# Context attention: context rows turned in 32x32 blocks on VectorE, scores contracted by row groups, one loop step per sequence

## The diff under test

The context rows are no longer transposed by TensorE. VectorE transposes them in 32x32 blocks from the loaded rows to `kT`, so that partition group a (32 partitions) holds one block b of 32 features of the 361 keys of its group. The queries are repeated on four partition groups (`q`, made by GpSimd; `qrep`), and the scores of key group a are summed over the four feature blocks b in a bank of their own, by matmuls that contract 32 rows. The loop has one step a sequence. The two maxima take two banks each. The last four loads put nine rows into each partition group; the rest of chunk 12 is cleared once by GpSimd.

```diff
-    plan = WHOLE_PLAN
-    R = 3
-    ITEMS = NB * R
     UN = 4
-    PER = UN * R
+    PER = UN
+    QD, NQ = 32, 4
+    KQ = CTX // NQ
+    NC = 12
+    KP = NC * QD
+    LONE = KQ - (NC - 1) * QD
+    MAIN = (NC - 1) * D
...
-            e = psb("e", [S, D])
-            qT = [psb(f"qT{i}", [D, S]) for i in range(2)]
-            rows_in = [psb(f"rows{i}", [D, 12, D]) for i in range(UN)]
-            ctxT = [psb(f"ctxT{i}", [D, CTX]) for i in range(2)]
-            probs = [psb(f"probs{i}", [S, CTX]) for i in range(2)]
+            e, q = psb("e", [S, D]), psb("q", [S, NQ, NQ, QD])
+            qrep = [psb(f"qrep{i}", [D, NQ, S]) for i in range(2)]
+            rows_in = [psb(f"rows{i}", [D, NC, D]) for i in range(UN)]
+            kT = [psb(f"kT{i}", [D, NQ, KP]) for i in range(2)]
+            probs = [psb(f"probs{i}", [S, NC, D]) for i in range(2)]
...
-            sbank = psp.ps("sbank", (128, 3 * 512))
-            front = [psp.ps(f"front{i}") for i in range(2)]
+            sbank = psp.ps("sbank", (128, NQ * 512))
+            front, pT_bank, h_bank, y_bank = psp.ps("front"), ...
...
+            def score_pair(i):
+                return sbank[0:S, 1024 * i:1024 * (i + 1)].rearrange("p (b c) -> p b c", b=2)[:, :, 0:KQ]
 SyncE: two loads a sequence before, five after
+                    sync.dma_start(rows_in[slot][:, 0:NC - 1, :],
+                                   ctx_rows[bass.ds(n, 1), 0:MAIN, :].rearrange("a (p c) d -> (a p) c d", p=D))
+                    for a in range(NQ):
+                        lo = MAIN + LONE * a
+                        sync.dma_start(rows_in[slot][QD * a:QD * a + LONE, NC - 1, :],
+                                       ctx_rows[bass.ds(n, 1), lo:lo + LONE, :].rearrange("a p d -> (a p) d"))
 TensorE, one step a sequence (t; u = t - 1, y = t - 2, c = t + 1)
+                    if u.exists(NB):
+                        at_least(pe, exp_done, 3 * u.index() + 3)
+                        turn_probs(u, 0)
+                    if t.exists(NB):
+                        n, slot = t.index(), t.phase(2)
+                        at_least(pe, q_read, n + 1)
+                        at_least(pe, k_turned, n + 1)
+                        at_least(pe, exp_done, 3 * n)
+                        for b in range(NQ):
+                            for a in range(NQ):
+                                i = pe.matmul(sbank[0:S, 512 * a:512 * a + KQ], qrep[slot][quad(a), b, :],
+                                              kT[slot][quad(a), b, 0:KQ], start=(b == 0), stop=(b == NQ - 1))
+                                if b == NQ - 1:
+                                    i.then_inc(s_ready[a // 2], 1)
+                    if u.exists(NB):
+                        values(u, 0, (u.phase(2) * 3) % 2)
+                        turn_probs(u, 1)
+                    if c.exists(NB):
+                        at_least(pe, q_made, n + 1)
...
+                        for b in range(NQ):
+                            pe.transpose(front[:, b * S:(b + 1) * S],
+                                         q[:, b, :, :].rearrange("p a d -> p (a d)"), st.ident[0:S, 0:S])
+                        pe.transpose(front[:, NQ * S:(NQ + 1) * S], e[:, :], st.ident[0:S, 0:S]).then_inc(f_ready, 1)
+                    if u.exists(NB):
+                        values(u, 1, (u.phase(2) * 3 + 1) % 2)
+                        turn_probs(u, 2)
+                    if y.exists(NB):
...
+                    if u.exists(NB):
+                        values(u, 2, (u.phase(2) * 3 + 2) % 2)
 ScalarE
+                    if u.exists(NB):
+                        keep_probs(u, 0)
+                        keep_probs(u, 1)
+                    if c.exists(NB):
+                        act.activation(qrep[...], front[:, 0:NQ * S]..., ACT.Copy).then_inc(q_read, 1)
+                        act.activation(eT[...], front[:, NQ * S:(NQ + 1) * S], ACT.Copy).then_inc(e_read, 1)
+                    if t.exists(NB):
+                        exponentials(t, 0)
+                    if u.exists(NB):
+                        keep_probs(u, 2)
+                    if t.exists(NB):
+                        exponentials(t, 1)
+                        exponentials(t, 2)
+                    if u.exists(NB):
+                        act.activation(hT[:, :], h_bank[:, 0:S], ACT.Copy).then_inc(hT_read, 1)
 GpSimd (the scale and shift of qT, which VectorE made before, is now made ahead of the transpose)
+                        pool.tensor_tensor(qtimes[:, :], e[:, :], wrow[:, 1, :], ALU.mult).then_inc(q_timed, 1)
+                        pool.tensor_tensor(q[:, :, :, :], qtimes broadcast to 4 copies, wrow[:, 0, :] broadcast, ALU.add)
 VectorE
-                            dve.tensor_scalar(qT[slot][:, :], front[0][:, 0:S], wsim[:, 2:3], wsim[:, 1:2], ALU.mult, ALU.add)
-                            dve.tensor_copy(eT[c.phase(PER) // R][:, :], front[0][:, 0:S]).then_inc(f_read, 1)
-                        dve.tensor_copy(ctxT[slot][:, base:past], front[(ph + 1) % 2][:, 0:past - base])
-                        dve.tensor_reduce(top3[slot][:, r:r + 1], sbank[0:S, lo:hi], AX.X, ALU.max)
...
+                        for i in range(2):
+                            at_least(dve, s_ready[i], 2 * (n + 1))
+                            dve.tensor_reduce(top2[two][:, i:i + 1], score_pair(i), AX.XY, ALU.max)
+                        dve.tensor_tensor(mx[:, bass.ds(n, 1)], top2[two][:, 0:1], top2[two][:, 1:2], ALU.max)
+                        dve.tensor_scalar(low[two][:, 0:1], mx[:, bass.ds(n, 1)], -1.0, None, ALU.mult)
+                    if c.exists(NB):
+                        at_least(dve, rows_loaded[c.phase(UN)], (c.index(PER) + 1) * 80)
+                        dve.transpose(kT[two][:, :, :].rearrange("p b (c k) -> p c b k", c=NC),
+                                      rows_in[c.phase(UN)][:, :, :].rearrange("p c (b d) -> p c b d", b=NQ))
...
```

More of the change, by code:

```diff
@@ L1351, in context_attention @@
         brow = sb("brow", [S, D])
-        wsim, bsim = sb("wsim", [D, 3]), sb("bsim", [S, 1])
+        wsim, bsim = sb("wsim", [D, 1]), sb("bsim", [S, 1])
+        wrow = sb("wrow", [S, 2, D])
         eT_all = sb("eT_all", [D, NB * S])
@@ L1366, in context_attention @@
+            rows_in = [psb(f"rows{i}", [D, NC, D]) for i in range(UN)]
+            kT = [psb(f"kT{i}", [D, NQ, KP]) for i in range(2)]
+            probs = [psb(f"probs{i}", [S, NC, D]) for i in range(2)]
             probsT = [psb(f"probsT{i}", [D, 4, S]) for i in range(2)]
-            top3 = [psb(f"top3{i}", [S, R]) for i in range(2)]
+            top2 = [psb(f"top2{i}", [S, 2]) for i in range(2)]
             low = [psb(f"low{i}", [S, 1]) for i in range(2)]
-            sum3 = [psb(f"sum3{i}", [S, R]) for i in range(UN)]
+            sum3 = [psb(f"sum3{i}", [S, 3]) for i in range(UN)]
@@ L1370, in context_attention @@
             inv = psb("inv", [S, 2])
             hT, ehT = psb("hT", [D, S]), psb("ehT", [D, S])
-            sbank = psp.ps("sbank", (128, 3 * 512))
-            front = [psp.ps(f"front{i}") for i in range(2)]
-            pT_bank, h_bank, y_bank = psp.ps("pT_bank"), psp.ps("h_bank"), psp.ps("y_bank")
+            sbank = psp.ps("sbank", (128, NQ * 512))
+            front, pT_bank, h_bank, y_bank = psp.ps("front"), psp.ps("pT_bank"), psp.ps("h_bank"), psp.ps("y_bank")
+            s_ready = [psem(f"s_ready{i}") for i in range(2)]
@@ L1392, in load @@
                     n = sync.value_load(st.order[0:1, bass.ds(place, 1)], min_val=0, max_val=NB - 1)
[L1393 to L1396, removed]
+                    sync.dma_start(rows_in[slot][:, 0:NC - 1, :],
+                                   ctx_rows[bass.ds(n, 1), 0:MAIN, :].rearrange("a (p c) d -> (a p) c d", p=D))\
+                        .then_inc(rows_loaded[slot], 16)
+                    for a in range(NQ):
+                        lo = MAIN + LONE * a
+                        sync.dma_start(rows_in[slot][QD * a:QD * a + LONE, NC - 1, :],
+                                       ctx_rows[bass.ds(n, 1), lo:lo + LONE, :].rearrange("a p d -> (a p) d"))\
                             .then_inc(rows_loaded[slot], 16)
-                for j in range(3):
-                    sync.dma_start(wsim[:, j:j + 1], ins["L1_xattn_w_sim"][j * D:(j + 1) * D].rearrange("(p a) -> p a", a=1))\
-                        .then_inc(w_in, 16)
+                sync.dma_start(wsim[:, :], ins["L1_xattn_w_sim"][0:D].rearrange("(p a) -> p a", a=1)).then_inc(w_in, 16)
+                for j in range(2):
+                    sync.dma_start(wrow[:, j, :], ins["L1_xattn_w_sim"][(j + 1) * D:(j + 2) * D].rearrange("(a n) -> a n", a=1)
+                                   .broadcast_to([S, D])).then_inc(w_in, 16)
                 sync.dma_start(bsim[:, :], ins["L1_xattn_b_sim"].rearrange("(a n) -> a n", a=1).broadcast_to([S, 1])).then_inc(w_in, 16)
+                sync.wait_ge(cleared, 1)
                 load(0, 0)
@@ L1410, in _ @@
                         n = it * UN + slot
```

(135 more changed lines are left out.)

104 lines of the change are left out of this document (25 added, 79 removed).

## What the kernel has to compute

```python
def _L1_xattn_ref(encoder_hc, decoder_hq, w_sim, b_sim, W_qv, b_qv):   # (32,100,128), (32,1444,128)
    w1, w2, w3 = (w_sim[:d], w_sim[d:2 * d], w_sim[2 * d:])
    Sim = (encoder_hc @ w1)[:, :, None] + (decoder_hq @ w2)[:, None, :] \
          + jnp.einsum('bid,bjd->bij', encoder_hc * w3, decoder_hq) + b_sim[0]
    A = jax.nn.softmax(Sim, axis=2)
    hq_hat = jnp.einsum('bij,bjd->bid', A, decoder_hq)
    Batt = jax.nn.softmax(jnp.max(Sim, axis=2), axis=1)
    hc_bar = jnp.einsum('bi,bid->bd', Batt, encoder_hc)[:, None, :]
    hc_hat = jnp.broadcast_to(hc_bar, encoder_hc.shape)
    feats = jnp.concatenate([encoder_hc, hq_hat, encoder_hc * hq_hat, encoder_hc * hc_hat], axis=-1)
    return feats @ W_qv + b_qv
...
x = x + _L1_xattn_ref(_layernorm(x, axis=-1), ctx_1024, L1_xattn_w_sim, L1_xattn_b_sim, L1_xattn_W_qv, L1_xattn_b_qv)
```

## Where the time went without the edit

| | |
|---|---|
| time before, median of 3 | 1564.02 us |
| the profiled execution's own time | 1570.9 us |
| its span | 1569.4 us, 39138 instructions |
| mean granted TensorE clock | 0.889 |
| TensorE busy, whole span | 1284.4 us (82%) |
| VectorE busy | 940.8 us (60%) |
| ScalarE busy | 627.6 us (40%) |
| GpSimd busy | 387.5 us (25%) |

### One profiled run, no edit

The page is one execution under the profiler, slowest core; times in us unless marked ns, Lnnn a source line. Parts: engine busy times, 40 slices in busy tenths (PEclk is TensorE's granted clock), DMA queues, the critical chain, the costliest instruction groups (busy, mean ns, idle before and its releaser), DMA issues. The chain is left out here.

```text
span 1569.4 us, 39138 instructions
## 1 busy us (share of the span) xinstructions
PE 1284.4 (82%) x12634; PEld 969.6 (62%) x12635; DVE 940.8 (60%) x3135; ACT 627.6 (40%) x1850; POOL 387.5 (25%) x617
## 2 busy tenths in 40 slices
PE   0799995899899899975492999999599999998353
PEld 0466663688689788864491455555377777775212
DVE  3577874566467555557145355555466666666876
ACT  0223231566466476652361233333134444341064
POOL 1455550000000055545451323222000000000032
PEclk9999998799899899995696599999799999996555
DMA  2000000100000000006222000000212222210001
GB/s 64 1 2 0 0 0 28 31 13 8 14 14 10 10 10 10 8 10 164 54 65 60 1 2 0 0 0 0 85 58 76 90 80 75 94 58 1 14 1 42
DMA packets 45698, 49.22 MB, mean 31 GB/s; under 512 B 15815, under 2 KB 37795, under 8 KB 45579
## 3 DMA queue, kind: packets, MB, share of 16 engines
q1 hardware_dynamic: 40096, 41.55, 8.8%
q0 software_dynamic: 3456, 5.20, 1.1%
q10 hardware_dynamic: 2026, 1.02, 0.2%
HBM read 41.36 MB, written 6.38 MB: 30 GB/s over the span
## 5 line engine op out<-in xcount | busy, mean ns | idle before, releaser
L502 POOL TENSOR_TENSOR a_split<-a_qk,all_headmask 128x400 f32<-128x400 f32 x128 | 106.5, 853 | 195.2 <-ACT a_qk L350 192.7
L357 ACT ACTIVATE a_probsT<-a_psum 100x800 f32<-100x800 f32 x64 | 53.6, 838 | 220.2 <-PE a_psum L292 220.2
L1457 PE MATMUL cp_h_bank<-cp_probsT,cp_rows 128*128 128x100 f32 (+1 forms) x768 | 106.9, 278 | 0.0
L1488 ACT ACTIVATE cp_probs<-cp_sbank,cp_low 100x512 f32<-100x512 f32 (+1 forms) x96 | 63.0, 657 | 108.7 <-DVE cp_low L1567 108.7
L1438 PE MATMUL cp_sbank<-cp_ctxT,cp_qT 128*100 128x512 f32 (+1 forms) x192 | 97.7, 591 | 1.5 <-ACT cp_probs L1488 1.3
L1457 PEld LDWEIGHTS cp_h_bank<-cp_probsT,cp_rows 128*128 128x128 f32 (+1 forms) x768 | 95.5, 191 | 3.2
L920 POOL TENSOR_SCALAR xb_probs<-xb_probs,xb_inv 100x128 f32<-100x128 f32 x128 | 77.2, 604 | 65.5 <-DVE xb_inv L858 65.4
L433 DVE RECIPROCAL a_rsum<-a_psum 128x100 f32<-128x100 f32 x64 | 50.1, 783 | 58.1 <-PE a_psum L326 58.1
L469 DVE TENSOR_TENSOR a_lowered<-a_psum,all_lower 128x400 f32<-128x400 f32 x64 | 36.8, 574 | 77.3 <-PE a_psum L300 77.3
L1555 DVE COPY cp_ctxT<-cp_front 128x512 f32<-128x512 f32 (+1 forms) x96 | 63.0, 656 | 30.4 <-PE cp_front L1429 30.2
L442 DVE TENSOR_REDUCE a_top<-a_psum 100x8 f32<-100x800 f32 x64 | 63.2, 987 | 26.4 <-PE a_psum L262 26.4
(11 more groups left out here) (435 smaller groups left out, 3451.6 us busy)
## 6 DMA issues: line engine op xcount, KB each, us to landing
cp_rows<-in_ctx SPq DMA_DIRECT2D x32, 704.0 KB
ex_xin<-routed SPq DMA_DIRECT2D x32, 64.5 KB, 1.8
ex_w<-in_L_ffn_W SPq DMA_DIRECT2D x2, 1024.0 KB
ex_back<-answers SPq DMA_DIRECT2D x4, 400.0 KB
xa_rows<-in_ctx SPq DMA_DIRECT2D x8, 192.0 KB
xm_rows<-in_ctx SPq DMA_DIRECT2D x8, 128.0 KB
xb_rows<-in_ctx SPq DMA_DIRECT2D x16, 64.0 KB
out<-all_xs SPq DMA_DIRECT2D x16, 50.0 KB
```

The lines of the kernel that those rows point to most:

```text
L502: ins = pool.tensor_tensor(split[slot][:, w, :, :], q[:, w:w + 1, :].broadcast_to([D, HG, S]), st.headmask[:, :].rearrange("p (g a) -> p g ...
L1457: i = pe.matmul(h_bank[:, 0:S], rows_in[u.phase(PER) // R][0:size, c, :], probsT[u.phase(2)][0:size, j, :], start=(c == 0), stop=(c == 11))
L1488: act.activation(probs[slot][:, lo:hi], sbank[0:S, lo:hi], ACT.Exp, bias=low[slot][:, 0:1], accum_out=sum3[u.phase(PER) // R][:, r:r + 1]) ...
```

## On the chip

Run time went down by 0.71%.

The change made the kernel faster: 1554.58 us (median of 3 runs, 1553.61 to 1554.91) against 1564.02 us, a ratio of 0.9929 with a 95% interval of 0.9901 to 0.9957. The profiled execution has a span of 1553.4 us. The forecast was 1577 us with a range of 1545 to 1600: the time lies inside the range, on the other side of no change.

The account below looks back on a forecast made before the run. The prediction took a ring through TensorE, VectorE and ScalarE to bound the new loop: its terms summed to 9.5 us, taken as about 9.4, so 0.4 us more per sequence, 13 us over 32: 1577 us, range 1545 to 1600.

Parts of the forecast that it names:

- TensorE set the pace before: Middle of the context loop: TensorE busy 50.00 of 50 us at full clock, about 9.0 us a sequence.
- VectorE's block transpose had slack: VectorE loses 2 us of copies and gains the block transpose, which was to fit without setting the pace.
- the forecast's 8.2 us: TensorE's own work a sequence after the change: about 9.0 - 1.9 + 0.6 + 0.5 us.
- All three forecast terms: TensorE's work a sequence: context-row transposes 1.9 us less, repeated-query transposes 0.6 us more, scores 0.5 us more.
- the ring that was to set the pace: New loop: probability transposes, scores, two maxima, short VectorE operations, then ScalarE's exponentials and copy; about 9.4 us a sequence.
- a risk in its last lines: Upward risk, unsized: ScalarE may still be copying the queries when the maxima are ready.
- The one faster outcome that the forecast priced: Row groups and reductions cost less than scaled; TensorE's 8.2 us sets the pace, 1538 us; any gain over 0.3%: chance 0.30.

## Review

### Why the prediction was wrong

**The main cause of the measured outcome.** TensorE was busy all the time in the loop before, and the change takes twelve row transposes a sequence off it. With twelve put back into the new kernel as work that nothing waits for, the period rose from 8.36 to 9.46 us and the time from 1554.6 to 1587.8 us, slower than before the change. With only the turn moved to VectorE and the old loop kept, the time fell to 1541.3 us, although TensorE then waited in every sequence for the load of context rows. So the relief of TensorE is the gain, and the other parts of the change gave more than two thirds of it back: the turn alone shortened the stage (this attention's stretch of the program) by 31.3 us, the whole change by 9.3 us.

**What was right, and what was luck.** The forecast said that TensorE set the pace before, and that its own work would fall from 9.0 to 8.2 us a sequence. VectorE's block transpose had slack, as forecast. With the second exponential of a sequence cut from 704 to 64 scores, which took ScalarE out of the way, the new kernel ran at 8.17 us a sequence. That this is the forecast's 8.2 us is luck. The table has TensorE's time in one sequence, counted from the start of each matmul to the start of the next, as means of some 20 sequences:

| TensorE, us a sequence | before | new loop, short second exponential | change | forecast |
|---|---|---|---|---|
| transposes of context rows | 1.53 | 0 | -1.53 | -1.9 |
| scores | 2.50 | 2.62 | +0.12 | +0.5 |
| four transposes of the repeated queries | 0 | 0.34 | +0.34 | +0.6 |
| transpose of `e`, with the wait behind it | 0.09 | 0.41 | +0.32 | none |
| turning the probabilities, values, output | 4.81 | 4.80 | -0.01 | none |
| sum | 8.93 | 8.17 | -0.76 | -0.8 |

All three forecast terms were too large, and TensorE got a wait of 0.32 us that the forecast did not have: the second four values need a copy by ScalarE that is not yet done. The errors cancel. The transposes came cheaper still in a row: with twelve put back at one place of the new loop they took 1.31 us.

The Trainium skill ("TensorE: Matmul & The Clock Gate", Why this matters for your kernels) gives four 32-row matmuls at once 3.07 times the throughput of one after the other, so they would take about 1.3 times as long as one full-row matmul. On the 2.43 us that four full-row score matmuls took in the new loop, that would be an estimated 0.7 us more. Measured against four full-row matmuls in their place, the sixteen by row groups took 0.19 us more, and the period was 0.39 us longer (8.36 us against 7.97 us); both are under the estimate.

**The step that failed: the ring that was to set the pace.** The forecast added up a ring of scores, two maxima, exponentials and the next sequence's turn to 9.4 us, found that more than the 8.93 us of before, and concluded 13 us slower. Two things were wrong in it.

First its terms, which were scaled from the busy times of groups:

| term | forecast | in the trace of after |
|---|---|---|
| four transposes of probabilities, to the scores | 0.6 | 0.49 |
| scores by row groups | 3.4 | 2.69 |
| two maxima | 1.95 | 1.73 |
| two short VectorE operations | 0.4 | 0.42 |
| ScalarE: two exponentials, the copy between them, a short exponential | 3.2 | 2.5 |
| sum | 9.5 | 7.8 |

The scores and ScalarE are most of it, 0.7 us each. The scores were scaled from the busy time of a group of four matmuls in the self-attention, 0.93 us for 400 columns, which counts the end of the last of them each time. In the same trace of before, the matmuls behind that group start 0.75 us after it, which is 0.68 us for 361 columns:

```profile
965.20 0.93 PE L289 MATMUL a_psum<-a_split,a_qk 32*100 32x400 f32 x8
...
965.95 0.85 PE L292 MATMUL a_psum<-a_lowered,a_ones 32*100 32x400 f32 x8
```

Sixteen in a row take 2.69 us, 0.67 us for each four. Of ScalarE's part, an exponential of 704 with its sum was put at 1.14 us; from its start to the start of the next activation the two took 0.97 and 0.82 us.

Secondly, the ring as it was drawn is not what binds. With the second maximum cut from 722 to 64 scores, the negated maximum that the exponentials wait for came 0.7 us earlier, and the period stayed at 8.36 us to the hundredth. The chain that binds leaves VectorE out: 0.49 us of turning, 2.62 us of scores, 1.5 us of first values and second turn on TensorE, then 3.6 us on ScalarE without a gap (copy of probabilities, copies of the queries and of `eT`, exponential, copy, exponential, short exponential), and 0.13 us to the next turn: 8.35 us. The forecast named ScalarE's copies of the queries only as a risk in its last lines. The binding chain is 0.19 us longer than the 8.17 us that TensorE needs with its own wait: shortening the exponential behind the last copy gained that much and no more. Nor did it help to leave out one matmul of the output, 0.22 us of TensorE's work that is no part of the chain: the period stayed at 8.36 us, and TensorE waited 0.19 us for a copy instead.

**Where the rest of the gain went.** The one faster outcome that the forecast priced, TensorE's 8.2 us setting the pace, was given 1538 us; the time was 1554.6. The saving a sequence in the middle of the loop was 0.57 us and not 0.8: a sequence took 8.93 us before and not 9.0, and takes 8.36 us now and not 8.2. Over 31 sequences 0.57 us is 17.7 us, but first to last sequence gave only 12.0 us: the old loop's first and last sequences were shorter than the middle ones (7.31 and 7.49 us against 8.93 us), while the new loop's first took 10.73 us against 8.36 us. TensorE had waited 4.1 us for the first exponentials there, and over the next 6.8 us its granted clock was 0.58, near the lower of its two levels (1.2 and 2.4 GHz). Its score matmuls ran 5.05 us, where later they take 2.69 us. At the end of the stage the profile of the new kernel loses 4.4 us more, part of it at a clock of 0.62 that the five kernels with small changes to the new loop did not show.

**What stays open.** How much the turn on VectorE alone could give is not shown: that kernel was held up by the loads of context rows, at 7.92 us a sequence, and no kernel with earlier loads or with a fifth buffer for them was run. Nor is it shown why the row groups lengthen the period by 0.39 us when their scores are only 0.19 us longer; the rest lies in the turn ahead of them and the values and turn behind them.

### What to carry to other kernels

Cost a matmul by the time from its start to the start of the next, not by its group's busy time: the busy times of TensorE's groups summed to more than the stretch. By busy time a transpose was 0.16 us and four row-group matmuls 0.93 us; by starts they were 0.13 and 0.75 us in the same trace. When a loop is redrawn as a ring, write each engine's queue into it in program order; the operation that binds may be a copy that stands ahead of the critical one, and a cut in the other arm, as of the maximum here, then gains nothing. When a bottleneck engine is relieved, try that part alone first: here it was worth 13 us more than the change that contained it (though its scores, over turned blocks, were not yet the true ones). Then look at what the relieved engine waits for next; here it was the loads, which had landed only 0.4 to 1.3 us ahead of their use. Where two of the trace's waits name different releasers at one place, see which of them had ended last.

### What the runs showed of the hardware

VectorE's transpose of 32x32 blocks in float32 runs at the pace of a copy: 128x512 took 701 ns, where a copy of that size took 686 ns, and 128x1536 took 1778 ns, 1.05 ns for each further element of a partition, although its output is written in strided pieces.

A VectorE product of two tensors in SBUF (`ehT`, 128x100) took 0.80 us where GpSimd made the repeated queries at the same time, and 0.26 us where it did not. The rows are of the changed kernel and of the kernel with the row transposes put back on TensorE, in which GpSimd's operation falls elsewhere (durations in ns: least, median, most):

```profile
L1612 DVE TENSOR_TENSOR cp_ehT<-cp_hT,cp_eT x28: 262/802/959, 1165.7 to 1391.3; 128x100 f32<-128x100 f32 x28
```

```profile
L1618 DVE TENSOR_TENSOR cp_ehT<-cp_hT,cp_eT x28: 261/264/301, 1161.1 to 1416.6; 128x100 f32<-128x100 f32 x28
```

The Trainium skill ("SBUF — State Buffer", SBUF: two separate sides) has VectorE and GpSimd take a shared pair of ports as an exclusive lock, held for a whole instruction, when VectorE reads two tensors from SBUF. These rows agree: in one step of the changed kernel GpSimd's operation ran from 1257.00 to 1258.27 us and the product from 1257.60 to 1258.39 us, so it ended 0.12 us behind GpSimd. The product is no part of the chain that sets the period.
